# A position bias added as two rounded identity products instead of one float32 product

**Profile.** How to read it: one execution, slowest core, us unless ns; L and a number is a source line. 1 busy time by engine, 2 the same in 40 slices (tenths; PEclk the granted TensorE clock), 3 DMA queues, 4 the chain that set the end, 5 groups by cost and what they waited for, 6 DMA issues and landing times.

```text
span 799.7 us, 12363 instructions
## 1 busy us (share of the span) xinstructions
PE 758.4 (95%) x4320; PEld 581.8 (73%) x4320; DVE 484.9 (61%) x821; ACT 401.4 (50%) x614; POOL 92.3 (12%) x86
## 2 busy tenths in 40 slices
PE   6999999999978999999999999999999879998994
PEld 5888888888867776777677767777777546886883
DVE  5654377533435668866785576554575647668656
ACT  5343233333335556655675566655665454464452
POOL 2010000270044000000000041000000000403503
PEclk9999999999999999999999999999999999999998
DMA  8462322432536778877885667666775332442641
GB/s 334 124 233 93 118 80 66 132 100 98 198 123 207 242 263 268 290 246 260 276 288 188 208 218 233 212 199 210 234 250 161 92 119 81 158 158 80 210 131 53
DMA packets 59751, 144.57 MB, mean 181 GB/s; under 512 B 6720, under 2 KB 6736, under 8 KB 59056
## 3 DMA queue, kind: packets, MB, share of 16 engines
q1 hardware_dynamic: 58112, 136.21, 52.3%
q0 software_dynamic: 1360, 7.23, 2.3%
q10 hardware_dynamic: 224, 0.39, 0.2%
HBM read 141.71 MB, written 2.10 MB: 180 GB/s over the span
## 4 chain that ended last, share of the span: by engine, by line
PE 82%; DVE 11%; issue 2%; ACT 2%; DMA 1%; POOL 1%; DVEq 0%; ACTq 0%; POOLq 0%
PE bank L461 25%; PE acc L461 16%; PE bank L632 7%; PE acc L713 7%; PE bank L581 6%; PE bank L691 6%; PE bank L674 5%; PE bank L600 5%; PE bank L613 4%; DVE score L1293 2%; DVE prob L1321 1%; DVE row_sum L1315 1%; DVE piece_top L1309 1%; DVE neg_max L1299 1%; PE bank L493 1%
## 5 line engine op out<-in xcount | busy, mean ns | idle before, releaser
L461 PE MATMUL bank<-feat_hi,a_hi 128*128 128x512 f32 x352 | 139.0, 395 | 10.2 <-DVE feat_lo L1084 7.4
L461 PE MATMUL bank<-feat_lo,a_hi 128*128 128x512 f32 x352 | 137.8, 392 | 0.0
L1084 DVE TENSOR_TENSOR a_lo<-a_raw,a_hi 128x1024 fp32r<-128x1024 f32 (+1 forms) x45 | 55.4, 1232 | 124.2 <-ACT a_hi L859 118.2
L978 ACT ACTIVATE t_ring<-bank 128x512 f32<-128x512 f32 x64 | 70.2, 1097 | 105.7 <-PE bank L600 105.7
L1315 DVE TENSOR_REDUCE row_sum<-prob 128x4 f32<-128x512 f32 x64 | 43.7, 683 | 90.4 <-ACT prob L993 90.0
L581 PEld LDWEIGHTS bank<-few_ctx,ak 128*128 128x128 f32 x512 | 62.8, 193 | 44.8 <-issue 42.5
L461 PE MATMUL acc<-b_hi,tile_hi 128*128 128x512 f32 x224 | 87.7, 392 | 3.6 <-issue 1.9
L461 PE MATMUL acc<-b_hi,tile_lo 128*128 128x512 f32 x224 | 87.2, 389 | 0.0
L461 PEld LDWEIGHTS bank<-feat_hi,a_hi 128*128 128x128 f32 x352 | 66.6, 189 | 27.4 <-issue 9.9
L632 PEld LDWEIGHTS bank<-t_ring,xn 128*128 128x128 f32 x512 | 62.7, 193 | 28.4 <-issue 28.4
L600 PEld LDWEIGHTS bank<-k_ring,wq 128*128 128x128 f32 x512 | 64.8, 192 | 18.5 <-issue 13.4
(11 more groups left out here) (108 smaller groups left out, 1106.4 us busy)
## 6 DMA issues: line engine op xcount, KB each, us to landing
ak<-ax SPq DMA_DIRECT2D x64, 512.0 KB, 3.9
wq<-wqn SPq DMA_DIRECT2D x64, 256.0 KB, 4.2
wv<-wvh SPq DMA_DIRECT2D x64, 256.0 KB, 3.4
wo<-bx SPq DMA_DIRECT2D x64, 256.0 KB, 4.0
a_raw<-w SPq DMA_DIRECT2D x22, 512.0 KB, 3.8
a_raw<-a SPq DMA_DIRECT2D x21, 512.0 KB, 4.1
b_raw<-b SPq DMA_DIRECT2D x34, 256.0 KB, 2.7
pair<-w SPq DMA_DIRECT2D x24, 352.0 KB, 4.5
```

The costliest lines, as they stand in the source:

```text
L461: mm = pe.matmul(out_ap, w, x, start=start and k == 0, stop=stop and k == len(products) - 1, skip_group_check=True)
L978: act.activation(t_ring[n // GH % 2][:].rearrange("p c b k h -> p (c b k h)")[:, n % GH:GH * N:GH], bank[0][:], ACT.Copy).then_inc(t_ok, 1)
L1084: return dve.tensor_tensor(out_ap, whole, high, ALU.subtract)
```

**Starting point.**

| | us |
|---|---|
| median of 3 runs (lowest, highest) | 802.4 (802.1, 803.47) |
| the profiled execution's own time | 801.79 |
| its span | 799.7 |
| TensorE busy in the span | 758.4 (95%) |
| VectorE busy | 484.9 (61%) |
| ScalarE busy | 401.4 (50%) |
| GpSimd busy | 92.3 (12%) |

**Reference program.**

```python
score = jnp.einsum('bqhd,bkhd->bhqk', h_q, h_k)
score = score + position_bias[None]
m = attention_mask[:, None]
score = jnp.where(m, score, -jnp.inf)
score = jax.nn.softmax(score, axis=-1)
score = jnp.where(m, score, 0.0)
attn = jnp.einsum('bhqk,bkhd->bqhd', score, h_v).reshape(b, lq, H * DH)
out = attn @ w_out.T
return hidden_states + out
```

**Patch.** The bias of the last 32 keys of all 32 heads is a second input, `biasF`, already in the order of the score columns (key by key, four heads side by side). It is loaded once, at the start of the second half of the first block, into two score buffers that are idle then. At the end of that block ScalarE rounds it into `a_hi[1]` and VectorE puts the rest into `a_lo[1]`, which are weight buffers that attention does not use. The identity matrix is made in a third score buffer and copied by ScalarE into a float32r tile. In the few-key branch the bias is now two matmuls of the rounded identity with the two parts. TensorE's wait for the identity moves from its first instruction to just before the first transposes. The loads of `bias_sb` per group stay.

```diff
+        ident_r = sb("ident_r", [P, P], F32R)
+        ident, ident_raw = ident_r[:].bitcast(F32), score[2][:, 0, :]
+        few_bias_hi = a_hi[1][:].rearrange("p w c k -> p (w c) k")
+        few_bias_lo = a_lo[1][:].rearrange("p w c k -> p (w c) k")
...
                 if h > 0:
                     load_a(a0, a0 % 2, a1[0])
+                    for part in range(2):
+                        sp.dma_start(score[part][:].rearrange("p b k -> p (b k)"), biasF[part]).then_inc(few_bias_dma, 16)
                 load_b(t0, t0 % 2, b1[0])
...
-            pe.wait_ge(ident_ok, 1)
...
             f, a, h = F1 - 1, 2 * A1 - 1, 1
+            pe.wait_ge(ident_ok, 1)
             transposes(0, 0, bank[2], normed)
...
                 def add_bias(n, g, j):
 
-                    pe.wait_ge(bias_dma[g % 2], 16 * (g // 2 + 1))
-                    rows = bias_sb[g % 2][:].rearrange("p (h k) -> p h k", h=GH)
                     if few:
-                        rows = rows[:, :, SEQ - FEW:].rearrange("p h k -> p k h").unsqueeze(1).broadcast_to([P, HB, FEW, GH])
-                        pe.matmul(bank[2][:].rearrange("p (b k h) -> p b k h", b=HB, h=GH), ident[:], rows, start=True, stop=False,
-                                  skip_group_check=True)
+                        if g == 0:
+                            pe.wait_ge(few_bias_ok, 2)
+                        for k, rows in enumerate((few_bias_hi, few_bias_lo)):
+                            pe.matmul(bank[2][:].rearrange("p (b k) -> p b k", b=HB), ident_r[:],
+                                      rows[:, g % GROUPS, :].unsqueeze(1).broadcast_to([P, HB, P]), start=(k == 0), stop=False,
+                                      skip_group_check=True)
...
+            def few_bias_heads():
+
+                act.wait_ge(few_bias_dma, 2 * 16)
+                act.wait_ge(a_used, 2 * A1)
+                for part in range(2):
+                    act.activation(few_bias_hi[:, part * GH:(part + 1) * GH, :], score[part][:], ACT.Copy).then_inc(few_bias_hi_ok, 1)
...
                 if h == 0:
+                    act.wait_ge(ident_set, 2)
+                    act.activation(ident_r[:], ident_raw, ACT.Copy).then_inc(ident_ok, 1)
...
             chunk(0, 3, bank[3])
+            few_bias_heads()
...
+            def few_bias_rests():
+
+                for part in range(2):
+                    dve.wait_ge(few_bias_hi_ok, part + 1)
+                    low(few_bias_lo[:, part * GH:(part + 1) * GH, :], score[part][:],
+                        few_bias_hi[:, part * GH:(part + 1) * GH, :].bitcast(F32)).then_inc(few_bias_ok, 1)
...
             tile_rest(m, m % 2, hidden[m % 2])
+            few_bias_rests()
```

More of the change, by code:

```diff
@@ L85, with decoder_kernel @@
 LOW_BITS = 0xFFF
-def decoder_kernel(nc, xT, ctxT, ctxF, x_tok, mask, consts, ad, a1, b1, ax, wqn, wvh, bx, bias, w3, out):
+def decoder_kernel(nc, xT, ctxT, ctxF, x_tok, mask, consts, ad, a1, b1, ax, wqn, wvh, bx, bias, biasF, w3, out):
     with ExitStack() as ctx:
@@ L157, in decoder_kernel @@
         exponent = sb("exponent", [P, TT])
-        ident = sb("ident", [P, P])
+        ident_r = sb("ident_r", [P, P], F32R)
+        ident, ident_raw = ident_r[:].bitcast(F32), score[2][:, 0, :]
+        few_bias_hi = a_hi[1][:].rearrange("p w c k -> p (w c) k")
+        few_bias_lo = a_lo[1][:].rearrange("p w c k -> p (w c) k")
         table_in, table_out = sb("table_in", [P, 1]), sb("table_out", [P, 1])
@@ L196, in decoder_kernel @@
         mask_ok, key_scale_ok = sem("mask_ok"), sem("key_scale_ok")
+        few_bias_dma, few_bias_hi_ok, few_bias_ok = sem("few_bias_dma"), sem("few_bias_hi_ok"), sem("few_bias_ok")
         few_dma, ctx_dma = sem("few_dma"), sem("ctx_dma")
@@ L347, in _ @@
         def _(pool):
-            pool.memset(ident[:], 0.0).then_inc(ident_set, 1)
+            pool.memset(ident_raw, 0.0).then_inc(ident_set, 1)
             pool.wait_ge(ident_set, 1)
             pool.memset(exponent[:], -0.5)
-            pool.affine_select(out=ident[:], in_=ident[:], compare_op=ALU.not_equal, fill=1.0, base=0,
-                               pattern=[[-1, P]], channel_multiplier=1).then_inc(ident_ok, 1)
+            pool.affine_select(out=ident_raw, in_=ident_raw, compare_op=ALU.not_equal, fill=1.0, base=0,
+                               pattern=[[-1, P]], channel_multiplier=1).then_inc(ident_set, 1)
             pool.dma_start(const[:], consts).then_inc(const_dma, 16)
@@ L492, in transposes @@
                 for t in range(TT):
-                    mm = pe.transpose(bank_[:, t * P:(t + 1) * P], src[:, t, c * P:(c + 1) * P], ident[:])
+                    mm = pe.transpose(bank_[:, t * P:(t + 1) * P], src[:, t, c * P:(c + 1) * P], ident)
                 mm.then_inc(feat_mm, 1)
@@ L607, in add_bias @@
                 def add_bias(n, g, j):
-                    pe.wait_ge(bias_dma[g % 2], 16 * (g // 2 + 1))
-                    rows = bias_sb[g % 2][:].rearrange("p (h k) -> p h k", h=GH)
                     if few:
-                        rows = rows[:, :, SEQ - FEW:].rearrange("p h k -> p k h").unsqueeze(1).broadcast_to([P, HB, FEW, GH])
-                        pe.matmul(bank[2][:].rearrange("p (b k h) -> p b k h", b=HB, h=GH), ident[:], rows, start=True, stop=False,
-                                  skip_group_check=True)
-                    else:
+                        if g == 0:
[4 more added lines that the diff above has]
+                                      skip_group_check=True)
+                    else:
+                        pe.wait_ge(bias_dma[g % 2], 16 * (g // 2 + 1))
+                        rows = bias_sb[g % 2][:].rearrange("p (h k) -> p h k", h=GH)
                         rows = rows[:, j, :].unsqueeze(1).broadcast_to([P, HB, SEQ])
-                        pe.matmul(bank[2][:].rearrange("p (b k) -> p b k", b=HB), ident[:], rows, start=True, stop=False,
+                        pe.matmul(bank[2][:].rearrange("p (b k) -> p b k", b=HB), ident, rows, start=True, stop=False,
                                   skip_group_check=True)
@@ L657, in turn @@
                         j = n % GH
-                        mm = pe.transpose(bank[3][:, 0:P], prob[n % 2][:].rearrange("p b k -> p (b k)")[:, j:N:GH], ident[:])
+                        mm = pe.transpose(bank[3][:, 0:P], prob[n % 2][:].rearrange("p b k -> p (b k)")[:, j:N:GH], ident)
                     else:
                         for b in range(HB):
-                            mm = pe.transpose(bank[3][:, b * P:(b + 1) * P], prob[n % 2][:, b, :], ident[:])
+                            mm = pe.transpose(bank[3][:, b * P:(b + 1) * P], prob[n % 2][:, b, :], ident)
                     mm.then_inc(turned_mm, 1)
@@ L1490 @@
         "bias": g["L0_xattn_position_bias"].reshape(GROUPS, GH, SEQ, SEQ).transpose(0, 2, 1, 3).reshape(GROUPS, P, GH * SEQ),
+        "biasF": g["L0_xattn_position_bias"][:, :, SEQ - FEW:].reshape(2, GROUPS // 2, GH, SEQ, FEW)
+                 .transpose(0, 3, 1, 4, 2).reshape(2, P, GROUPS // 2 * P),
         "w3": np.concatenate([pair(g["L0_ffn_Wg"], g["L0_ffn_Wu"], F3), out_maps(g["L0_ffn_Wd"], F3)], axis=2),
```

**Predicted.** Groups were taken as bound by TensorE's nearly full stream or the wait cycle through VectorE, the bias lying on both. Saving 1.28 us in 16 groups, 20.5 us, gives 781.9 us; with 1 us for late loads, 783 us, range 780 to 788.

**Effect.** Run time went down by 2.5%.

The kernel went from 802.1 us (median of 5 runs, 800.25 to 803.47) to 782.34 us (median of 5 runs, 780.72 to 782.88): the ratio is 0.9754, with a 95% interval of 0.9735 to 0.9772. The profiled execution took 782.88 us, its span is 781.1 us, 18.6 us less than before.

The account below looks back on a forecast made before the run.

Parts of the forecast that it names:

- The term of the sum: Bias of the few-key branch, per group of four heads: 1.74 - 0.46 = 1.28 us saved, 20.5 us for 16 groups.
- The path: Attention groups: whether TensorE or the chain of waits through VectorE binds, a shorter bias shortens the group.
- TensorE's full stream: Stretch of the attention stage: TensorE is busy 88.87 of 90 us, so its matmuls are close to the bound.
- the cycle that runs through VectorE: Waits through VectorE's softmax and back to TensorE; the bias takes 1.74 us there, between one head's values and the next group's scores.
- The added work: Head of attention: two ScalarE copies of 0.60 to 0.69 us each fit a 1.8 us gap; two VectorE subtractions, also small.
- The allowance for late loads: Attention stage: groups some 5% shorter raise the DMA share from 0.82 to about 0.86; 1 us allowed.
- the sum without it: Whole kernel: 20.5 us saved over 16 groups gives 781.9 us, before 1 us for loads that come late.
- The stated way to lose: Bias product: rereading 128 columns four times is the slow part and stays; nothing saved, about 804.5 us; slower has chance 0.02.
- the step between columns: Old bias operand: stride of one head row between neighbouring columns, in full float32, taking 1.74 us in two passes.

**Why the prediction came out right.**

**What was predicted.** 783 us, range 780 to 788, faster with a chance of 0.95. Measured: 782.34 us against 802.1 us before.

**The main cause.** The bias product of a group is 1.27 us shorter on the chain of waits: 0.47 us for two rounded products of contiguous columns in place of 1.74 us for one float32 product that read neighbouring columns 512 bytes apart. For 16 groups that is 20.3 us, against 19.8 us timed. Most of it is the rounding: with rounded parts that still lie 512 bytes apart the pair took 0.55 us and the kernel 783.6 us. With every addition of the change in place, but the old product back, the kernel took 802.05 us beside 802.07 us for the kernel before: nothing else in the change moves the time.

**The term of the sum.** Forecast were 0.46 us for the new pair, taken from the 0.23 us between the starts of other rounded matmuls of the same shape, and 1.28 us saved per group. The chain shows 0.47 and 1.27 us.

**The path.** The prediction held that the bias lies both in TensorE's full stream and in the cycle that runs through VectorE, so the saving counts whichever of the two binds. The trace agrees for both: a group in which the chain passes through VectorE fell from 26.20 to 24.93 us, a group in which it stays on TensorE from 25.30 to 24.02 us, and the idle time of TensorE for VectorE's probabilities stayed at 2.5 us. With the low product left out too, the cycle shortened by a further 0.24 us a group.

**The added work.** Two ScalarE copies were to fit into a gap of 1.8 us. They took 1.14 us and ScalarE still waited 0.66 us. This held, and the run with the old product back shows no cost either.

**The allowance for late loads.** 1 us was allowed for it, and a DMA share of 0.86 in the busiest stretch was expected from shorter groups. The share became 0.84, but it does not follow the length of a group closely: without the low product, with still shorter groups, it was 0.81 in the same stretch. TensorE's waits for a weight load between 235 and 610 us are one of 0.3 us before and one of 1.2 us after, but with the old product back and all else as after it is one of 0.7 us. Single waits of this size do not show that the shorter group caused them; whether the allowance was earned stays open. The timed 782.34 us lies between the sum without it (781.9 us) and the forecast with it (783 us), so that the total came out close does not test this term. Two other losses are seen in the traces: 0.66 us more in "issue" ahead of the last block, and the low clock at the first bias product.

**The stated way to lose.** It was that reading the same 128 columns four times over, and not the step between columns, makes the product slow, which would have stayed. One float32 product of contiguous columns, still read four times, took 0.86 us, and the kernel 787.88 us. So that was not the cause. Naming the step as the cause was right for the float32 product only: the rounded pair is short with the step too (0.55 us), so the change would have won nearly as much had the step stayed.

**What was not worked out in the prediction.** It named the step between columns and the float32 type together, without their shares, and the shares depend on the order in which they are taken. The layout alone (with it the bias also moved to another tile, which was not tested apart): 1.74 to 0.86 us per group, 14.2 us timed. Rounding on top of it: 0.86 to 0.47 us per group, 6.2 us for 16 groups, against 787.88 to 782.34 us, 5.5 us timed. Taken the other way round, rounding alone, with the old step kept, already reached 0.55 us per group and 783.6 us. The two overlap: rounding takes away nearly all of the price of the step.

The Trainium skill, "FP8 and Floating Point Precision" (TensorE Precision Notes), says that a true float32 product makes four passes through the array. The trace agrees in time: for 512 columns read from contiguous values the float32 product took 0.86 us and one rounded product 0.23 us, a ratio of 3.7. The profile shows it as two records, not four.

The Trainium skill, "SBUF — State Buffer" (Door 1: The DMA port swizzle, the note on cachelines), says that an access that crosses to a new 16-byte line pays a penalty, so that strides are free only within four float32 values. The float32 product agrees (1.74 against 0.86 us). The rounded products, of four bytes a value too, hardly do: with neighbouring columns 512 bytes apart they took 0.55 against 0.47 us for two. Here the measurement decides.

**What to carry to other kernels.**

Look for a matmul that only adds or moves data and costs more than its columns should: compare its share of the chain with a product of the same shape in the same kernel (here 1.74 us beside 0.94 us in float32 and 0.23 us for each rounded one). A value used many times can be split into two rounded parts once, in an idle gap, and then costs two short products each time. Where a float32 product must stay, lay its moving operand out in the order of the columns first; here the run that did this was 14 us faster than the kernel before, of 20 us in all, while for rounded operands the order was worth only about 1 us.

**What the runs showed of the hardware that was not expected.**

The step of the moving operand was almost free for rounded operands (0.47 to 0.55 us for two products) and went with twice the time for a float32 one (0.86 to 1.74 us). What in the hardware makes that difference is not shown.

The granted clock fell for some 3 us just before or at the first bias product, in the profiled executions of the kernel before and of the kernel after. In those of the four experiments it stayed up there, but fell later, to a mean of 0.62 between 250 and 254 us and to 0.70 between 624 and 628 us with the contiguous float32 bias, to 0.57 between 628 and 632 us with the strided rounded parts, to 0.57 between 636 and 640 us with the old product back, and to 0.68 between 624 and 628 us without the low part. The windows of the kernel before, then of the kernel after, then of the kernel without the low part (columns as above, the clock is the third number from the end):

```profile
230.00:234.00 4.00, 2.20 (x16) 1.98 (x16) 0.09 (x2) 1.66 (x2) 3.16 (x7) 0.95 0.75 258
234.00:238.00 4.00, 3.17 (x15) 2.58 (x15) 0.00 (x0) 1.68 (x2) 4.00 (x3) 0.63 0.59 201
238.00:242.00 4.00, 3.71 (x20) 2.21 (x19) 0.00 (x0) 1.52 (x2) 4.00 (x3) 1.00 0.59 185
```

```profile
234.00:238.00 4.00, 2.51 (x21) 2.13 (x19) 0.00 (x0) 2.25 (x3) 3.88 (x3) 1.00 0.61 197
238.00:242.00 4.00, 3.54 (x15) 3.35 (x16) 0.00 (x0) 0.94 (x2) 4.00 (x3) 0.57 0.64 205
```

```profile
234.00:238.00 4.00, 2.31 (x19) 1.93 (x18) 0.00 (x0) 2.40 (x3) 4.00 (x3) 1.00 0.70 216
238.00:242.00 4.00, 4.00 (x37) 3.96 (x36) 0.00 (x0) 0.95 (x2) 4.00 (x3) 1.00 0.51 183
```

A mean of 0.57 and 0.63 in four microseconds is a clock of 1.2 GHz for most of them and 2.4 GHz for the rest. Ahead of the fall TensorE had been idle in part: 2.51 of 4 us busy in the kernel after. Yet without the low part it was busy for only 2.31 of 4 us in the same window and the clock stayed, so this alone does not tell the two apart. Eight key products in the low stretch, and the same eight at the full clock:

```profile
238.46 2.08 PE L586 MATMUL bank<-few_ctx,ak 128*128 128x128 f32 x8 [1.23 <-DMA ak<-ax]
```

```profile
237.54 1.16 PE L586 MATMUL bank<-few_ctx,ak 128*128 128x128 f32 x8 [1.00 <-DMA ak<-ax]
```

With the old product back and the full clock there, the first score product started at 240.17 us, against 241.62 us in the kernel before: 1.45 us that the bias product, the same in both, does not explain. So in a single profile a difference of 1 to 2 us at one place can come from where in the run such a fall lands, and is no verdict on the change; the per-group time on the chain is the safer measure. How much of the timed medians the falls account for is not shown.
